# A spectral convolution block on one core: a shorter seam between the forward and the inverse half

**Trace summary.** One profiled execution on the slowest core, in us unless ns is written; L12 is line 12 of the kernel. 1 busy time (PEld: TensorE's weight loads), 2 busy tenths in 40 slices (PEclk: granted clock), 3 DMA queues, 4 the chain that ended last, 5 costly groups with the idle time before them and its releaser, 6 DMA issues.

```text
span 937.7 us, 19937 instructions
## 1 busy us (share of the span) xinstructions
PE 775.2 (83%) x7766; PEld 542.0 (58%) x7766; DVE 583.3 (62%) x1765; ACT 415.7 (44%) x602; POOL 431.7 (46%) x423
## 2 busy tenths in 40 slices
PE   0678889888988965565459999999999999999984
PEld 0567778777887744444335565655556565554541
DVE  5997888778501634332307676767777676776663
ACT  0454454444520321111104566555555655556562
POOL 1686777677710000000003656556565655656565
PEclk9878898889965988777569999999999999999997
DMA  9488898788978999999662667685866777585532
GB/s 358 146 269 254 288 304 253 247 282 318 317 280 339 362 418 420 419 419 420 253 172 90 220 227 251 231 262 205 287 228 216 259 253 246 200 291 202 185 129 91
DMA packets 126291, 248.76 MB, mean 265 GB/s; under 512 B 8054, under 2 KB 82934, under 8 KB 114806
## 3 DMA queue, kind: packets, MB, share of 16 engines
q1 hardware_dynamic: 124150, 243.16, 73.1%
q10 hardware_dynamic: 2048, 4.33, 1.2%
HBM read 176.03 MB, written 71.43 MB: 264 GB/s over the span
## 4 chain that ended last, share of the span: by engine, by line
POOL 28%; issue 19%; DMA 17%; PE 17%; DVE 16%; SPq 4%; ACT 1%; POOLq 0%; DVEq 0%; ACTq 0%
POOL arena L488 15%; POOL l_r L480 11%; DMA arena<-in_w_spec 10%; DVE ln_st L968 7%; DVE gn_st L919 6%; PE ps L550 5%; DMA extra<-spec_y 3%; PE ps L534 3%; PE ps L516 3%; PE ps L603 2%; PE ps L657 1%; DMA arena<-in_x 1%; SPq L358 1%; DMA arena<-spec_x 1%; POOL arena L453 1%
## 5 line engine op out<-in xcount | busy, mean ns | idle before, releaser
L480 POOL TENSOR_TENSOR l_r<-l_w,minus_half 128x8 f32<-128x8 f32 x64 | 105.4, 1647 | 409.3 <-DVE l_w L960 409.3
L488 POOL TENSOR_TENSOR arena<-arena 128x1024 f32<-128x1024 f32 x64 | 151.8, 2372 | 6.8 <-ACT arena L873 6.8
L851 ACT ACTIVATE arena<-ps,gn_cur 128x1024 f32<-128x1024 f32 x64 | 71.3, 1115 | 169.7 <-PE ps L678 169.7
L673 PE MATMUL ps<-arena,skip_s 128*128 128x512 f32 x256 | 124.7, 611 | 13.4 <-DMA arena<-spec_x 8.4
L968 DVE BATCH_NORM_STATS2 ln_st<-ps 128x6 f32<-128x128 f32 x512 | 107.4, 279 | 41.4 <-PE ps L516 41.4
L1062 DVE TENSOR_TENSOR arena<-ps,arena 128x1024 f32<-128x1024 f32 x64 | 78.4, 1224 | 85.3 <-PE ps L719 85.3
L603 PE MATMUL ps<-arena,extra 128*16 128x128 f32 x2048 | 83.2, 324 | 49.3 <-DMA arena<-in_w_spec 47.3
L764 ACT ACTIVATE extra<-ps 128x512 f32<-128x512 f32 x128 | 76.3, 596 | 85.3 <-DVE ln_st L968 85.3
L1074 DVE BATCH_NORM_STATS2 l_st<-ps 128x6 f32<-128x128 f32 x512 | 107.6, 283 | 7.6 <-PE ps L691 5.8
L603 PEld LDWEIGHTS ps<-arena,extra 128*16 128x16 f32 x2048 | 69.8, 115 | 64.5 <-DMA arena<-in_w_spec 51.7
L534 PE MATMUL ps<-extra,arena 128*64 128x128 f32 x1024 | 79.7, 304 | 25.2 <-POOL arena L453 25.2
(11 more groups left out here) (70 smaller groups left out, 1090.3 us busy)
## 6 DMA issues: line engine op xcount, KB each, us to landing
arena<-in_x SPq DMA_DIRECT2D x64, 1024.0 KB, 6.1
arena<-in_w_spec SPq DMA_DIRECT2D x14, 4224.0 KB
out_dram<-arena SPq DMA_DIRECT2D x64, 512.0 KB, 3.3
spec_x<-arena SPq DMA_DIRECT2D x128, 128.0 KB, 3.1
spec_x<-arena SPq DMA_DIRECT2D x64, 256.0 KB, 2.6
arena<-spec_x SPq DMA_DIRECT2D x32, 512.0 KB, 7.0
arena<-spec_x SPq DMA_DIRECT2D x8, 1024.0 KB
extra<-spec_x SPq DMA_DIRECT2D x8, 1024.0 KB
```

The costliest lines, as they stand in the source:

```text
L480: nc.gpsimd.tensor_tensor(l2_r[i % 2][:, :], l2_w[i % 2][:, 3, :], minus_half[:, :], ALU.pow)\
L488: nc.gpsimd.tensor_tensor(ob[i % 2], r2[i % 2], xb[:, k * STEP:(k + 1) * STEP], ALU.add)\
L673: nc.tensor.matmul(banks(e, 1), skip_s[:, :], lats[:, e, :, :], start=True, stop=False)
```

**Timings so far.**

| | before |
|---|---|
| time, median of three | 942.28 us |
| profiled execution, its own time | 939.53 us |
| span of its profile | 937.7 us |
| TensorE busy | 775.2 us (83%) |
| VectorE busy | 583.3 us (62%) |
| ScalarE busy | 415.7 us (44%) |
| GpSimd busy | 431.7 us (46%) |
| moved by DMA | 248.76 MB, mean 265 GB/s |
| mean granted TensorE clock | 0.896 |

**Computes.**

```python
def _sht(x):
    xf = jnp.fft.rfft(x, axis=-1) * (2.0 * np.pi / NLON)
    return jnp.einsum('bckm,mlk->bclm', xf, _PCT_FWD)     # Legendre table
def _isht(f):
    xk = jnp.einsum('bclm,mlk->bckm', f, _PCT)
    return jnp.fft.irfft(xk, n=NLON, axis=-1, norm='forward')

def block(x):                    # x: group norm of the input, groups of 4 channels
    y = _ln_ch(x, ln1_g, ln1_b)
    xf = _sht(y)
    w = w_spec_r + 1j * w_spec_i                         # 128 x 128 x 32 x 32
    yf = jnp.einsum('bihw,oihw->bohw', xf[:, :, :32, :32], w)
    yf = jnp.pad(yf, ...)
    y = _isht(yf)
    y = _gelu(y + _conv1x1(x, skip_w, skip_b))
    z = _ln_ch(y, ln2_g, ln2_b)
    z = _conv1x1(_gelu(_conv1x1(z, fc1_w, fc1_b)), fc2_w, fc2_b)
    return _gelu(y + z)

out = x + block(_gn(x))
```

**Patch.** The last sample's latitude products are no longer done before the mixing: its waves are loaded in four parts, two of its sixteen chunks are done before the mixing (`last_latitudes(0)`), and two more behind every second `centre`, into a free part of the same PSUM banks. Slot 2's weights are loaded in pieces between the parkings; slot 0 is freed in four pieces by the first product, and the last chunk's weights come in four pieces. Three of the first sample's four inverse slices stand ahead of the last product. The loads of products go over ScalarE's issue, and the first sample's pixels behind the parking. VectorE and ScalarE share the copy out of PSUM by columns instead of by partition groups. In stage one, the latitudes of the sample before stand ahead of the longitudes, the row scale ahead of the second row sums, and the group norm's factors are written straight into their table.

```diff
@@ SyncE, behind the forward stage
-            load_weights(2, 2)
+            sp.wait_ge(s_tb, TOTAL)
+            load_piece(2, 2, 0)
+            park_waves(PAIRS, 0, 0)
+            load_piece(2, 2, 1)
+            park_waves(PAIRS, 0, 2, (0,))
+            for e in range(2):
+                sp.wait_ge(s_fo[e], 128 * B)
+            for k in range(4):
+                sp.dma_start(zh[1][:, 8 * k:8 * k + 8, :],
+                             scratch[1].rearrange("(q k c) -> q k c", q=128, c=C)
+                             [:, 8 * k:8 * k + 8, :]).then_inc(s_zl[k], 16)
+            load_piece(2, 2, 2)
+            load_piece(2, 2, 3)
             sp.wait_ge(s_dft, TOTAL)
-            sp.wait_ge(s_xe, 2 * B - 2)
+            sp.wait_ge(s_leg, 2 * B - 2)
             load_weights(3, 3)
-            sp.wait_ge(s_xe, 2 * B)
-            for j in range(SLOTS):
+            for k in range(4):
+                sp.wait_ge(s_m0, k + 1)
+                load_piece(SLOTS, 0, k)
+            for j in range(1, SLOTS):
                 sp.wait_ge(s_mix, j + 1)
                 load_weights(j + SLOTS, j)
...
+            sp.wait_ge(s_mix, CHUNKS - SLOTS)
             sp.dma_start(inv_p, inv_legendre).then_inc(s_ip, 16)
+            for k, (t0, t1) in enumerate(PIECES):
+                sp.dma_start(wt[SLOTS - 1][:, t0:t1, :, :], w_spec[CHUNKS - 1, :, t0:t1, :, :]).then_inc(s_wp[k], 16)
...
-            for i in range(SLICES):
+            for i in range(SLICES - 1):
                 park_slice(0, i, 0)
+            load_pixels(0, 0)
+            load_pixels(0, 1)
+            sp.wait_ge(s_ya, CHUNKS)
+            sp.wait_ge(s_yd, CHUNKS)
+            for q in (2, 3):
+                dst, src = chunk_rows(CHUNKS - 1, q)
+                sp.dma_start(dst, src).then_inc(s_yo[1], 16)
+            sp.wait_ge(s_yo[1], 64 * CHUNKS // 2)
+            dst, src = product_rows(0, 0, CHUNKS - 1, CHUNKS)
+            sp.dma_start(dst, src).then_inc(s_yt, 16)
+            load_pixels(0, 2)
+            park_slice(0, SLICES - 1, 0)
             sp.wait_ge(s_zo, 32 * SLICES)
             for k in range(TURNS):
                 turn_spectrum(k, 0)
-            load_products(1, 0, CHUNKS, s_yt)
+            load_pixels(0, 3)
@@ TensorE
-                    if on(r - LAG):
-                        longitudes(s * BATCHES + r - LAG, r - LAG)
-                    if r == 7 and on(-1, True):
-                        if on(1, True):
-                            pe.wait_ge(s_gcp, s + 2)
-                        for i in range(2):
-                            latitudes(s - 1, 1 - h, i)
+                    if r == 7 and 0 < s < B - 1:
+                        pe.wait_ge(s_gcp, s + 2)
+                        for i in range(2):
+                            latitudes(s - 1, 1 - h, i)
...
+                    if on(r - LAG):
+                        longitudes(s * BATCHES + r - LAG, r - LAG)
...
             def product(j, e, slot, loaded, first, real=0):
...
+                    if j == 0 and blk in (1, 3, 5):
+                        ins.then_inc(s_m0, 1)
...
             def centre(j):
...
+                if j % 2 == 0 and j < CHUNKS - 2:
+                    ins = last_latitudes(j // 2 + 1)
                 ins.then_inc(s_cx, 1)
...
             pe.wait_ge(s_f1, 1)
+            last_latitudes(0).then_inc(s_lp, 1)
+            pe.wait_ge(s_de, TOTAL)
             centre(0)
...
-            for i in range(SLICES):
+            for i in range(SLICES - 1):
                 inverse_slice(0, i, True)
+            product(CHUNKS - 1, 1, SLOTS - 1, CHUNKS // SLOTS, False, MODES)
+            inverse_slice(0, SLICES - 1, True)
@@ ScalarE, in the mixing
+            for j in range(CHUNKS):
+                copy_product(j)
+                store_chunk(j, range(2 if j == CHUNKS - 1 else 4))
+                if j == CHUNKS - SLOTS:
+                    for e in range(2):
+                        act.wait_ge(s_yo[e], 64 * (CHUNKS - SLOTS) // 2)
+                    load_products(0, 0, CHUNKS - SLOTS, s_yt0)
+                if j == CHUNKS - 2:
+                    for e in range(2):
+                        act.wait_ge(s_yo[e], 64 * ((j + 2 - e) // 2))
+                    load_products(0, CHUNKS - SLOTS, CHUNKS - 1, s_yt1)
+            act.wait_ge(s_yo[1], 64 * CHUNKS // 2)
+            dst, src = product_rows(0, 1, CHUNKS - 1, CHUNKS)
+            nc.scalar.dma_start(dst, src).then_inc(s_yt, 16)
+            act.wait_ge(s_il, SLICES)
+            load_products(1, 0, CHUNKS, s_yt)
@@ VectorE
                     if on(r):
                         row_sums(n, r, 0)
+                    if r % 2 == 0 and on(r - 2):
+                        row_scale(s * (BATCHES // 2) + r // 2 - 1, (r // 2 - 1) % 2)
                     if on(r):
                         row_sums(n, r, 1)
...
-                    if r % 2 == 0 and on(r - 2):
-                        row_scale(s * (BATCHES // 2) + r // 2 - 1, (r // 2 - 1) % 2)
```

More of the change, by code:

```diff
@@ L188, in build @@
         s_zh = [sem(f"s_zh{s}") for s in range(2)]
+        s_zl = [sem(f"s_zl{k}") for k in range(4)]
         s_leg = sem("s_leg")
+        s_lp = sem("s_lp")
+        s_lx = sem("s_lx")
         s_xe = sem("s_xe")
@@ L195, in build @@
         s_mix = sem("s_mix")
+        s_m0 = sem("s_m0")
+        s_wp = [sem(f"s_wp{k}") for k in range(4)]
         s_ya = sem("s_ya")
@@ L277, in load_weights, with park_waves, turn_waves @@
                 sp.dma_start(wt[s], w_spec[j, :, :, :, :], max_dma_last_dim=RUN).then_inc(s_wl[s], 64)
[L279 to L292, removed]
+            def park_waves(p, h, r, halves=(0, 1)):
+                sp.wait_ge(s_de, (2 * p + h) * BATCHES + r - LAG + 1)
+                for e in halves:
+                    for dst, src, done in wave_rows(h, r - LAG - 1, e):
+                        sp.dma_start(dst, src).then_inc(done, 16)
+            def turn_waves(p, h, half):
                 if half == 0:
-                    if last:
-                        sp.wait_ge(s_leg, 2 * (2 * p + h) - 3)
                     for e in range(2):
@@ L314, in forward @@
                 for r in range(BATCHES):
-                    last = not on(r)
+                    if s == B:
+                        continue
                     if r % 2 == 0 and on(r - LAG - 1):
@@ L318, in forward @@
                     if r == LAG and on(-1, True):
-                        turn_waves(p, h, 0, last)
-                    if r == (LAG if last else 5) and on(-1, True):
-                        turn_waves(p, h, 1, last)
+                        turn_waves(p, h, 0)
+                    if r == (LAG if s == B - 1 else 5) and on(-1, True):
+                        turn_waves(p, h, 1)
                     if r % 2 == 0 and on(r - 1):
@@ L357, in _ @@
-            j = CHUNKS - SLOTS
-            sp.dma_start(inv_p, inv_legendre).then_inc(s_ip, 16)
[L359 to L366, removed]
@@ L577, in _ @@
             over_samples(pe, forward)
-            pe.wait_ge(s_xe, 2 * B)
+            for i in (6, 7):
+                latitudes(B - 2, 0, i)
+            pe.wait_ge(s_xe, 2 * B - 2)
             pe.wait_ge(s_f1s, 1)
-            pe.wait_ge(s_gtab, B)
+            pe.wait_ge(s_gab, B)
             nc.tensor.matmul(banks(6, 1)[:, 0:HID], c_center[:, :], fc1_s[:, :], start=True, stop=True)
@@ L587, in _, with last_latitudes @@
                 .then_inc(s_f1c, 1)
+            def last_latitudes(i):
+                pe.wait_ge(s_zl[i // 2], 16)
+                for j in (2 * i, 2 * i + 1):
+                    for sel, (_, t0, terms) in enumerate(chunk_orders(j)):
+                        for r in range(2):
+                            rows = slice(64 * r, 64 * r + 64)
+                            at = (B + j % 2) * TERMS + t0
+                            ins = nc.tensor.matmul(banks(6 + r, 1)[:, at:at + terms], zh[1][rows, 2 * j + sel, :],
+                                                   c_leg[rows, j, t0:t0 + terms], start=True, stop=True)
+                return ins
             def product(j, e, slot, loaded, first, real=0):
-                pe.wait_ge(s_wl[slot], 64 * loaded)
+                last = j == CHUNKS - 1
+                if not last:
+                    pe.wait_ge(s_wl[slot], 64 * loaded)
                 pe.wait_ge(s_xs, j + 1)
@@ L597, in product @@
                 for blk in range((TERMS + 3) // 4):
+                    if last and blk in (0, 2, 4, 6):
+                        pe.wait_ge(s_wp[blk // 2], 16)
                     for r in range(2):
@@ L632, in _ @@
                     product(j, e % 2, e, jj + 1, False)
[L633 to L638, removed]
+            for j in range(CHUNKS - SLOTS, CHUNKS - 1):
+                centre(j + 1)
+                product(j, j % 2, j % SLOTS, CHUNKS // SLOTS, False)
             pe.wait_ge(s_ip, 16)
@@ L644, in inverse_slice @@
                 if first:
[L645 to L650, removed]
+                    at = (6, 0, 6, 6)[i]
+                    if i == 0:
```

(48 more changed lines are left out.)

115 lines of the change are left out of this document (68 added, 47 removed).

**Forecast.** From last forward sample to first inverse step, the mixing's weights were taken to set the pace (16 chunks at about 420 GB/s). Gains of 11 + 13 + 2 = 26 us off 942.3 gave 916 us, range 905 to 926.

**Effect.** New time over old: 0.9739, so faster.

The kernel after takes 919.73 us (median of four runs, 913.25 to 921.14), against 942.55 us for the kernel before in the same comparison: a ratio of 0.9739, with a 95% interval of 0.9686 to 0.9792, so 2.6% faster. The profiled execution took 919.88 us, and its span is 918.1 us, 19.6 us less than before.

A forecast was written before the change was run, and what follows sets the result against it.

The forecast's parts named there:

- the front of the seam: From the last forward sample into mixing: first product some 15 us earlier, weight stream gains idle queue time; 11 us off.
- the forward stage: Stage before the mixing: one small VectorE copy less, row scales and latitudes in an earlier place; 2 us off.
- the later samples: Samples after the seam: their 54.6 us rhythm was taken as unchanged.
- The back of the seam: Mixing's end to first inverse step: three slices, parking and twelve chunks' load run ahead of the last product; 13 us off.
- The way to slower: Eight forward samples: moved latitudes and row scales stall TensorE or VectorE some 4 us each, giving 948 us; slower 0.03.

**Why the prediction was right in its total, and which of its terms were not.**

I had forecast 916 us, within 905 to 926 us, and the kernel takes 919.73 us. The direction, the range and nearly the size held. The sum behind them did not: it took 11 us off at the front of the seam, 13 us at its back and 2 us in the forward stage. Measured, it is about 5, 5 and 12 us. That the total held is luck: two terms 14 us too large and one 10 us too small nearly cancelled. What I had assumed of the later samples held: from the second step's skip products to the end of the span it is 451.0 us before and 450.7 us after.

**The main cause of the measured gain.** About half of it comes from the forward stage, and from one wait in it, that of the longitude products for their scaled table. With only the two orders of that stage changed (latitude products ahead of the longitude products, the row scale ahead of the second row sums), the kernel before went from 942.3 to 929.8 us, which is 12.4 of 22.8 us. With the whole seam shortened and those orders put back it took 931.2 us, 11.1 us less than before, though its forward stage was itself 7.7 us longer than that of the kernel before. The traces part the two cleanly: the eighth sample's group average is copied at 227.1 us before and at 216.7 us after, 10.4 of the 19.6 us between the spans, and what follows it takes 710.6 and 701.4 us, the other 9.2 us. With the orders alone it is copied at 217.1 us, and 711.2 us follow.

**The step that failed: the forward stage, counted at 2 us.** I took it for one small VectorE copy less and for row scales and latitudes in an earlier place, and gave no wait for it. The trace of the kernel before had the wait: from 80 to 230 us TensorE stood idle for 16.7 us before the longitude products, for the scaled table, and GpSimd, which makes that table, for 36.6 us for the row scale behind the second row sums. A sample took 30.75 us. The wait cost more than its own length: behind its longest piece in each sample (1.99 us) TensorE ran at the lower clock for a while, and the same eight transposes took 1.97 us there and 1.09 us in other places. In that stretch the clock was 0.90 before. With the row scale moved alone it was 0.99, a sample took 27.2 us and the kernel 925.5 us. With the latitudes moved alone the wait of the longitude products is gone, the clock is at 0.94, and the kernel takes 925.9 us. The Trainium skill describes this in "TensorE: Matmul & The Clock Gate", section "HAM oscillation — how this bites in real kernels": waits between pieces of work let the gate fall back, so that the next piece starts at half rate. Its case is a wait for a DMA; here it is one for another engine's table, and the 1.97 against 1.09 us of this trace agree in size. Not every wait brings the fall here: with the row scale alone put back in the kernel after, the transposes took 1.09 us right behind a wait of 1.34 us.

**What the two orders did together.** Each alone takes off 16 to 19 us, and both together 12.4 us. They are two ways out of the same wait, and with both of them a sample takes 28.5 us, with stretches at the lower clock (0.93 from 80 to 230 us). With the row scale alone put back, a sample of the kernel after takes 27.7 us and the kernel 912.6 us. That this is worth some 7 us is likely; why the clock falls with both orders and less with one is open.

**The front of the seam, counted at 11 us.** The mechanism is there and its size was too large. The first product starts 16.3 us earlier, as I had said (15 us), but 11.4 us of that are the forward stage's: with its orders changed alone, the first product starts at 289.4 instead of 300.8 us. So the 15 us came true by luck. The seam itself gives 4.9 us. The pause of the DMA engines at the first product is gone (423 GB/s from 290 to 300 us, against 116 in the kernel with the orders alone), and two latitude halves of 7.01 us each are out of the way; against that stand the earlier samples' latitudes, which now hold back the last transposes by 3.9 us, and the last waves, whose parking takes 6.84 us beside the weights and which TensorE awaits for 8.64 us, while the DMA engines move only 210 GB/s from 260 to 270 us.

**The back of the seam, counted at 13 us.** I had placed three inverse slices in the wait for the last weights, and their spectrum load with them, at no price. Two things go wrong there. First, the weights lose their lead: the product of chunk 14 is only 2.7 us ahead of that in the kernel with the orders alone, after 5.2 us at chunk 12, and from 410 to 430 us, with the spectrum load beside the weights, the DMA engines move 382 instead of 419 GB/s. The inverse Legendre table, which is now issued ahead of the last chunk's weights instead of behind them, is worth another 2.5 us of the stream by its size (1024 KB at 419 GB/s, an estimate); no run moved it alone, so how the loss parts between the two is open. Second, the spectrum load needs 24.65 us beside the stream of weights, ends at 431.8 us, and the slices behind it (5.49 us) push the last product to 437.4 us. At the end of the last product the kernel after is 2.3 us behind the one with the orders alone, after that lead of 5.2 us. What follows is shorter, as forecast: 8.8 us less up to the first inverse longitude product, and 3.5 us less behind it, since the load for the second sample no longer holds up TensorE. From chunk 12 to the second step this leaves about 5 us. With the last product put ahead of the slices it ended at 437.2 instead of 440.7 us, the fourth slice waited 1.33 instead of 10.54 us, and the kernel took 915.5 us. In the kernel with the row scale alone put back, the slices did fit into the wait as I had meant, from 421.2 us, and the last product ended at 432.1 us.

**The way to slower that I had named** (moved latitudes and row scales stall the forward samples by 4 us each) has the wrong sign for each of the two moves. It has a true grain in their sum: the second move takes back some of what the first one gives.

**What to carry to other kernels.**

When a change is named after its largest part, price its small moves from the waits too: here two moved lines in a loop over eight samples were worth as much as the rebuilt seam. Read for each engine what ended its idle time in the steady loop, and where a trace shows a stretch at the lower clock behind a short wait of TensorE, count the two together. Two changes that end the same wait do not add up, so try each alone before keeping both; and work that is put "into a wait" ahead of the critical instruction must have its inputs by then, otherwise it belongs behind that instruction.

**What the runs showed that I had not expected.**

- The load of twelve chunks of the spectrum, small beside a 4.3 MB chunk of weights, took 23.72 us behind the pixels before, 24.02 us in the kernel with the orders alone, and 24.65 us on ScalarE's issue after, beside the weights. Moving it to another issuing engine did not make it shorter.
- The kernel after is less steady than the one with the forward orders alone: its runs spread over 7.9 us (913.25 to 921.14), those of the other over 0.7 us (929.55 to 930.20). Which part of the change brings that was not tested.
- With the whole seam and the old forward orders, the forward stage ran at a granted clock of 0.79 from 104 to 184 us against 0.87 in the kernel before, though the engines' work there is in the same order but for one small VectorE copy. The trace is of the longest of its four runs (933.83 us, the median is 931.19 us).
